# The scan's running sum moved from VectorE to accumulating DMAs issued by GpSimd

## The chip, the cores and the metric

The kernel runs on one core of one Trainium2 chip. The metric is device time in microseconds (us); the kernel before takes 1465.73 us, the median of three runs between 1462.96 and 1477.86. Engines are called as in the profile: PE (TensorE matmul), PEld (its weight loads), DVE (VectorE), ACT (ScalarE), POOL (GpSimd), SP (the engine that issues the loads).

## What is computed

The reference is a stack of eight layers on `x` of 4 x 256 tokens x 256 features. Each adds its output to `x`: context attention, an NF4 feed-forward, a 16-head attention against `ctx` with normed queries and keys, a layer of experts, a state-space scan, a 16-head causal attention followed by experts, a second scan, and a ternary feed-forward. The scan reads only `ctx` and a gate made from `x`, so its 16 states can be worked out long before the layer that needs them:

```python
def step(state, inp):
    d, b, c, u = inp
    dA = jnp.exp(d[..., None] * A)                      # A: 256 x 16
    state = state * dA + (d * u)[..., None] * b[:, None, :]
    y = jnp.einsum('bdn,bn->bd', state, c)              # sum over the 16 states n
    return (state, y)
...
y = y + D[None, :, None] * x                            # the running sum starts from D * u
```

## The kernel before

The kernel is written engine by engine: each class (`ContextHeads`, `CausalLayer`, ...) has a method for each engine, and the order of the instructions on an engine is the order in which the method issues them. Engines wait for each other only through semaphores, which the program counts by hand (`wait_ge`, `then_inc`). Nothing reorders anything.

Two of the layers are **head stages**: `KeyNormedHeads` (the attention against `ctx`; "key stage" below) and `CausalHeads` ("causal stage"). Both run a loop over 16 heads, index `j`. In each turn of the loop PE projects head `j`, turns and mixes the attention weights of head `j-1`, and makes the scores of head `j`; ACT evicts and exponentiates, DVE takes row maxima, inverts sums and copies from PSUM, POOL makes the low halves of split weights (`split`, L1048; `split_qk`, L1403; `split_v`, L1408) and, in the key stage, squares the queries (L1059).

Each head stage has a **guest**: a `Scan` whose 16 states are worked off beside the 16 heads, state `n` in turn `j = n`. The 256 channels are two halves, `e = 0` and `e = 1`, each 128 partitions x 1024 tokens in f32 (512 KB). For a state and a half there are five steps:

- `decay_step` (L572, ACT): `exp(a * delta)` into `decay[e]`
- `feed_step` (L582, POOL): `du * B` into `fed[e]`; it waits until the scan of the state before has read `fed[e]`
- `scan_step` (L589, DVE): the recurrence over the tokens, into `state[e]`
- `weigh_step` (L596, DVE): `state[e] *= C`, in place
- `sum_step` (L602, DVE): `y[:, e] += state[e]`, then counted on the semaphore `y_added`

There is one `state[e]` for each half, so the scan of state `n+1` may not start before the sum of state `n` has read it: `scan_step` waits on `y_added`. `B` and `C` of a state come by one 1 MB load into `bc[n % 2]` (`load_rows`, L563, SP), which is issued once both halves of the state two before it are weighed. `vector_begin` (L552) starts `y` as `D * u`, and `end_sums` waits for the last sum at the end of the stage.

On DVE a turn of the loop is: scan (half 0), inverts (L989, or L1357) and adds of an earlier head's output, weigh and sum (half 0), scan (half 1), copies of the turned weights (L999, or L1382), weigh and sum (half 1), in the key stage the key norms (L1028), copies of the mixed values (L1034, or L1390), row maxima (L978, or L1351). On POOL it is, in the key stage: feed of the next state (half 0), the two query squares, feed (half 1), the split of the next head's weights. In the causal stage: feed (half 0), `split_qk` of the next head, feed (half 1), and in odd turns `split_v`. ACT divides the exponentials by their sums (L907, or L1313) after the inverts.

Of the kernel before, what the change touches and what calls it, by code (L numbers as in the profile page):

```python
# [6 lines left out]
ALU = mybir.AluOpType  # L7
# [362 lines left out]
class Scan:  # L370
# [16 lines left out]
    def __init__(self, core, name, free, in_banks, x_banks, dt_banks, y=None):  # L387

        self.c, self.name, self.free = core, name, free
        self.in_banks, self.x_banks, self.dt_banks = in_banks, x_banks, dt_banks  # L390
        c = core
        c.place(c.SCAN_AT)
        self.decay = [c.carve([P, BATCH, SEQ]) for _ in range(self.EC)]
        self.fed = [c.carve([P, TOK]) for _ in range(self.EC)]
        self.state = [c.carve([P, TOK]) for _ in range(self.EC)]
        self.bc = [c.carve([P, 2, TOK]) for _ in range(2)]
        end = c.at
        assert end == c.SCAN_AT + c.SCAN_SCRATCH
        c.place(c.SCAN_AT)
        self.pre = c.carve([P, self.EC, TOK])  # L400
        self.small = c.carve([P, self.EC, TOK])
        self.in_w = c.carve([P, self.DI])
        self.taps = c.carve([P, self.TAPS, self.DI])
        self.x_w = c.carve([P, self.EC, 40])
        self.dt_w = c.carve([self.RANK, self.DI])
        self.dbl = c.carve([40, TOK])
        c.place(max(end, c.at))
        self.u = c.carve([P, self.EC, TOK])
        self.delta = c.carve([P, self.EC, TOK])
        self.du = c.carve([P, self.EC, TOK])  # L410
        self.y = self.u if y is None else y
        self.cols = c.carve([P, self.EC, 24])
        self.exp_a = c.carve([P, self.EC, self.STATES])
        self.a = c.carve([P, self.EC, self.STATES])
        self.bc_dram = c.scratch(name + "_bc_dram", [2 * self.STATES, TOK])
        n = self.STATES * self.EC
        (self.loaded, self.taps_ready, self.in_ready, self.conv_copied, self.u_ready,
         self.dbl_ready, self.dbl_copied, self.bc_stored, self.pre_ready, self.dt_ready, self.abs_ready,
         self.small_ready, self.series_begun, self.series, self.a_ready, self.zeroed, self.bc0_loaded, self.bc1_loaded,
         self.decay_ready, self.fed_ready, self.scan_ready, self.weighed_ready, self.y_added), self.past = c.signals(  # L420
            "scan", loaded=80, taps_ready=1, in_ready=4, conv_copied=4, u_ready=2, dbl_ready=2,
            dbl_copied=2, bc_stored=16, pre_ready=4, dt_ready=4, abs_ready=2, small_ready=2, series_begun=2, series=2 * 11,
            a_ready=2,
            zeroed=2, bc0_loaded=4 * n, bc1_loaded=4 * n, decay_ready=n, fed_ready=n, scan_ready=n,
            weighed_ready=n, y_added=n + 2)


    def sync_load(self, sp):
# [120 lines left out]
    def vector_begin(self, dve):  # L549
        dve.wait_ge(self.series, 2 * self.SERIES_STEPS + self.past["series"])  # L550
        for e in range(self.EC):
            dve.tensor_scalar(self.y[:, e, :], self.u[:, e, :], self.cols[:, e, 6:7], None,  # L552
                              ALU.mult).then_inc(self.y_added, 1)
            dve.memset(self.decay[e][:, :, 0:1], 0.0).then_inc(self.zeroed, 1)


# [26 lines left out]

    def scan_step(self, dve, n, e):
        if n:
            dve.wait_ge(self.y_added, 2 * n + 1 + e + self.past["y_added"])
        dve.wait_ge(self.decay_ready, 2 * n + e + 1 + self.past["decay_ready"])
        dve.wait_ge(self.fed_ready, 2 * n + e + 1 + self.past["fed_ready"])
        dve.tensor_tensor_scan(self.state[e][:, :], self.decay[e][:, :, :].rearrange("p b l -> p (b l)"),  # L589
                               self.fed[e][:, :], 0.0, ALU.mult, ALU.add).then_inc(self.scan_ready, 1)  # L590
# [5 lines left out]
        eng.tensor_tensor(self.state[e][:, :], self.state[e][:, :], self.bc[n % 2][:, 1, :],  # L596
                          ALU.mult).then_inc(self.weighed_ready, 1)

    def sum_step(self, dve, n, e):
        dve.wait_ge(self.weighed_ready, 2 * n + e + 1 + self.past["weighed_ready"])  # L600
        dve.wait_ge(self.y_added, 2 * n + e + 1 + self.past["y_added"])
        dve.tensor_tensor(self.y[:, e, :], self.y[:, e, :], self.state[e][:, :], ALU.add).then_inc(self.y_added, 1)  # L602

    def end_sums(self, dve):
        dve.wait_ge(self.y_added, 2 * self.STATES + 2 + self.past["y_added"])


class ScanLayer:
# [78 lines left out]
class KeyNormedHeads:  # L687
# [283 lines left out]
    def vector(self, dve):  # L971
        c, guest = self.c, self.guest
# [28 lines left out]
        for j in range(self.HEADS + 1):  # L1001
# [10 lines left out]
                invert(j - 1, 3)  # L1012
            if j < guest.STATES:
                guest.weigh_step(dve, j, 0)
                guest.sum_step(dve, j, 0)
                guest.scan_step(dve, j, 1)
            if j:
                copy_turned(j - 1, 0)
# [1 line left out]
                guest.weigh_step(dve, j, 1)  # L1020
            if j:
                copy_turned(j - 1, 2)
            if j < guest.STATES:
                guest.sum_step(dve, j, 1)
            if j < self.HEADS:
                for t in range(NH):
                    dve.wait_ge(*self.at("rms_ready", 3 * j + t + 1))
# [15 lines left out]
    def gpsimd(self, pool):  # L1043
        guest = self.guest

        def split(h):
            pool.wait_ge(*self.at("high_ready", h + 1))
            pool.tensor_tensor(self.low[h % 2], self.w[h % 2][:, 0:self.v_at], self.high[h % 2].bitcast(F32),  # L1048
                               ALU.subtract).then_inc(self.sems["low_ready"], 1)

        split(0)
        for e in range(2):
            guest.feed_step(pool, 0, e)
        for j in range(self.HEADS):
            if j + 1 < guest.STATES:
                guest.feed_step(pool, j + 1, 0)
            for t in range(NH):
                pool.wait_ge(*self.at(("p0_free", "p1_free")[t], (4, 3)[t] * j + 2))
                pool.tensor_tensor(self.q_sq[:, half(t)], self.q[:, half(t)], self.q[:, half(t)],  # L1059
                                   ALU.mult).then_inc(self.sems["q_squared"], 1)  # L1060
            if j + 1 < guest.STATES:
                guest.feed_step(pool, j + 1, 1)
            if j + 1 < self.HEADS:
                split(j + 1)

    def wait(self, eng):

# [3 lines left out]
class CausalHeads:  # L1071
# [272 lines left out]
    def vector(self, dve):  # L1344
        c, guest = self.c, self.guest
# [19 lines left out]
        for j in range(self.HEADS + 1):  # L1365
# [8 lines left out]
                invert(j - 1, 1)  # L1374
            if j < guest.STATES:
                guest.weigh_step(dve, j, 0)
                guest.sum_step(dve, j, 0)
                guest.scan_step(dve, j, 1)
            if j:
                for n in range(3):  # L1380
# [2 lines left out]
                                    c.bank[2 + n][:, :]).then_inc(self.sems["turned_copied"], 1)  # L1383
            if j < guest.STATES:
                guest.weigh_step(dve, j, 1)
                guest.sum_step(dve, j, 1)
            if j:
                for t in range(NH):
                    dve.wait_ge(*self.at("mixed", 2 * (j - 1) + t + 1))
# [8 lines left out]
    def gpsimd(self, pool):  # L1398
# [16 lines left out]
        for j in range(self.HEADS):  # L1415
            if j + 1 < guest.STATES:
                guest.feed_step(pool, j + 1, 0)
            if j + 1 < self.HEADS:
                split_qk(j + 1)
            if j + 1 < guest.STATES:  # L1420
                guest.feed_step(pool, j + 1, 1)
            if j % 2 == 1 and j + 1 < self.HEADS:
                split_v((j + 1) // 2)

    def wait(self, eng):

# [1388 lines left out]
```

## Time and profile before

| | us |
|---|---|
| median of three runs | 1465.73 |
| lowest and highest | 1462.96, 1477.86 |
| the profiled execution, device time | 1476.62 |
| its span, first to last instruction | 1474.8 |
| key stage, loop in steady state | 24.0 a head |
| causal stage, loop in steady state | 19.8 a head |

The profiled execution lies 10.9 us above the median, inside the spread of the runs; 1.8 us of its time lie outside the span. In the page an engine's busy share is an average over the whole span; what a stage is bound by is seen in its own stretch and in the chain of work that ended last, which is followed back from the last instruction through whatever released each step.

### The profile page before, as it was taken

To read this page: it belongs to the slowest core of one execution; us is meant where nothing else is said; L and a number is where in the kernel's file an instruction comes from. 1 tells how busy PE (TensorE), PEld (TensorE's weight loads), DVE (VectorE), ACT (ScalarE), POOL (GpSimd) and SP (SyncE) were. 2 spreads that over 40 slices of the span, in tenths; PEclk is the share of its full clock that TensorE was granted. 3 is DMA by queue.
4 is the path that set the end of the run, shared out by engine and by line. 5 is a ranking of instruction groups with operands and counts; after the bars stand their busy time and mean duration, and the time that the engine had idled before them with its cause. 6 is when DMAs were issued, how large, how long until landed. Compare 5 with 4: busy or idle time off the path is not lost.

```text
span 1474.8 us, 16162 instructions
## 1 busy us (share of the span) xinstructions
PE 1266.2 (86%) x5469; PEld 907.5 (62%) x5469; DVE 1019.6 (69%) x1223; ACT 760.1 (52%) x1652; POOL 545.9 (37%) x314
## 2 busy tenths in 40 slices
PE   8897578999999997869758999999997799998565
PEld 4454266767676664358427777777765688886232
DVE  3769689888989883139749999999953433334544
ACT  3452467777767673433255666666633333332542
POOL 1205435454535330147315433344303455553000
PEclk9999779999999999879889999999996899998886
DMA  2000221212112101033021212222102443440000
GB/s 95 4 4 0 93 68 50 68 50 68 60 59 73 46 11 42 4 88 100 18 107 62 87 64 74 86 86 86 37 0 80 123 114 112 112 115 27 0 11 18
DMA packets 36325, 88.75 MB, mean 60 GB/s; under 512 B 6448, under 2 KB 12224, under 8 KB 35875
## 3 DMA queue, kind: packets, MB, share of 16 engines
q1 hardware_dynamic: 36259, 87.90, 19.2%
q8 instruction: 37, 0.61, 0.2%
q14 instruction: 29, 0.24, 0.1%
HBM read 86.38 MB, written 1.50 MB: 60 GB/s over the span
## 4 chain that ended last, share of the span: by engine, by line
PE 72%; DVE 13%; ACT 7%; issue 4%; DMA 2%; POOL 2%; SPq 0%; DVEq 0%; ACTq 0%; POOLq 0%
PE bank L1645 12%; PE bank L1662 7%; PE bank L846 6%; PE bank L1192 5%; PE bank L826 4%; PE bank L1259 4%; PE bank L856 4%; PE bank L786 4%; PE bank L1205 3%; PE bank L133 2%; PE bank L458 2%; PE bank L818 2%; PE bank L836 2%; PE bank L1247 2%; PE bank L1219 2%
## 5 line engine op out<-in xcount | busy, mean ns | idle before, releaser
L582 POOL TENSOR_TENSOR arena<-arena 128x1024 f32<-128x1024 f32 x64 | 181.7, 2841 | 259.3 <-DVE arena L589 246.8
L589 DVE TENSOR_TENSOR_SCAN arena<-arena 128x1024 f32<-128x1024 f32 x64 | 160.1, 2501 | 3.6 <-POOL arena L582 2.4
L1838 POOL TENSOR_TENSOR arena<-arena 128x512 f32<-128x512 f32 x68 | 95.6, 1411 | 88.9 <-DVE arena L1788 50.3
L596 DVE TENSOR_TENSOR arena<-arena 128x1024 f32<-128x1024 f32 x64 | 123.1, 1924 | 0.1
L1645 PE MATMUL bank<-h_high,w_high 128*128 128x512 f32 x272 | 109.0, 401 | 12.5 <-POOL w_low L1813 12.5
L1773 DVE TENSOR_TENSOR hidden_low<-arena,hidden_high 128x512 fp32r<-128x512 f32 x68 | 55.1, 846 | 89.8 <-ACT hidden_high L1708 89.5
L900 ACT ACTIVATE arena<-bank,arena 128x256 f32<-128x256 f32 x128 | 70.4, 566 | 76.3 <-DVE arena L983 76.3
L1645 PE MATMUL bank<-h_low,w_high 128*128 128x512 f32 x272 | 108.3, 398 | 0.0
L1645 PE MATMUL bank<-h_high,w_low 128*128 128x512 f32 x272 | 107.9, 397 | 0.0
L1788 DVE TENSOR_TENSOR arena<-arena,bank 128x512 f32<-128x512 f32 x68 | 46.1, 686 | 82.5 <-PE bank L1645 80.5
L846 PE MATMUL bank<-arena 128*128 128x256 f32 x256 | 85.5, 508 | 3.4 <-DVE arena L999 2.7
L1059 POOL TENSOR_TENSOR squares<-arena 128x512 f32<-128x512 f32 x32 | 64.0, 2003 | 43.8 <-ACT arena L919 43.8
L1662 PE MATMUL bank<-hidden_high,w_high 128*128 128x512 f32 x136 | 57.1, 420 | 26.3 <-DVE hidden_low L1773 11.9
L846 PEld LDWEIGHTS bank<-arena 128*128 128x128 f32 x256 | 66.0, 264 | 17.3 <-DVE arena L999 2.8
L1701 ACT ACTIVATE w_high<-arena 128x256 fp32r<-128x256 f32 x34 | 14.3, 420 | 119.1 <-PE bank L1662 119.1
L602 DVE TENSOR_TENSOR arena<-arena 128x1024 f32<-128x1024 f32 x32 | 71.0, 2218 | 1.1
L572 ACT ACTIVATE arena<-arena 128x1020 f32<-128x1020 f32 x64 | 69.5, 1135 | 2.6 <-DVE h_low L680 2.6
L1727 ACT ACTIVATE arena<-bank 128x512 f32<-128x512 f32 x68 | 39.8, 589 | 59.3 <-PE bank L1645 59.3
L1306 ACT ACTIVATE arena<-bank,arena 128x128 f32<-128x128 f32 (+1 forms) x128 | 51.9, 430 | 34.1 <-DVE arena L1351 34.1
L1645 PEld LDWEIGHTS bank<-h_high,w_high 128*128 128x128 f32 x272 | 52.8, 194 | 25.1 <-issue 13.9
L1813 POOL TENSOR_TENSOR w_low<-arena,w_high 128x512 fp32r<-128x512 f32 x34 | 51.1, 1506 | 44.1 <-ACT w_high L1695 43.7
L1403 POOL TENSOR_TENSOR w_low<-arena,w_high 128x512 fp32r<-128x512 f32 x16 | 23.6, 1472 | 115.7 <-ACT w_high L1284 115.7
(286 smaller groups left out, 3456.0 us busy)
## 6 DMA issues: line engine op xcount, KB each, us to landing
arena<-s_bc_dram SPq DMA_DIRECT2D x32, 1024.0 KB, 5.5
arena<-in_l2e_w_dram SPq DMA_DIRECT2D x25, 256.0 KB, 3.5
arena<-in_l_w_dram SPq DMA_DIRECT2D x16, 384.0 KB, 3.1
arena<-l2e_share_dram SPq DMA_DIRECT2D x22, 256.0 KB, 3.9
arena<-l1e_share_dram SPq DMA_DIRECT2D x18, 256.0 KB, 4.1
arena<-in_l_qk_dram SPq DMA_DIRECT2D x16, 256.0 KB, 5.8
arena<-in_l2e_w_dram SPq DMA_DIRECT2D x25, 128.0 KB, 3.2
arena<-in_l1e_w_dram SPq DMA_DIRECT2D x9, 256.0 KB, 3.8
```

The lines of the kernel that those rows point to most:

```text
L572: act.activation(self.decay[e][:, :, 1:], self.delta[:, e, :].rearrange("p (b l) -> p b l", b=BATCH)[:, :, 1:], ACT.Exp, scale=self.a[:, e ...
L582: pool.tensor_tensor(self.fed[e][:, :], self.du[:, e, :], self.bc[n % 2][:, 0, :], ALU.mult).then_inc(self.fed_ready, 1)
L589: dve.tensor_tensor_scan(self.state[e][:, :], self.decay[e][:, :, :].rearrange("p b l -> p (b l)"), self.fed[e][:, :], 0.0, ALU.mult, ALU. ...
L596: eng.tensor_tensor(self.state[e][:, :], self.state[e][:, :], self.bc[n % 2][:, 1, :], ALU.mult).then_inc(self.weighed_ready, 1)
L602: dve.tensor_tensor(self.y[:, e, :], self.y[:, e, :], self.state[e][:, :], ALU.add).then_inc(self.y_added, 1)
L846: mm = pe.matmul(bank[:, (b % 2) * SEQ:(b % 2 + 1) * SEQ], self.ctx_tok[:, 2 * b + k, :], self.probs_t[:, b, k * SEQ:(k + 1) * SEQ], start ...
L900: act.activation(self.probs[:, n, :], c.bank[2 + b][:, m * SEQ:(m + 1) * SEQ], ACT.Exp, bias=self.nbias[:, n:n + 1], scale=self.norm_scale ...
L1059: pool.tensor_tensor(self.q_sq[:, half(t)], self.q[:, half(t)], self.q[:, half(t)], ALU.mult).then_inc(self.sems["q_squared"], 1)
L1192: mm = pe.matmul(c.bank[t][:, :], w[:, at + k * P:at + (k + 1) * P], src[:, k, half(t)], start=i == 0, stop=i == len(terms) - 1)
L1645: mm = pe.matmul(c.bank[2 * t + g][:, :], (self.high, self.low)[a][s][:, (2 * g + k) * P:(2 * g + k + 1) * P], (c.h_high, c.h_low)[b][:, k ...
L1662: mm = pe.matmul(c.bank[4 + 2 * t + f][:, :], (self.down_high, self.down_low)[a][:, f * P:(f + 1) * P], (c.hidden_high, c.hidden_low)[b][: ...
L1838: pool.tensor_tensor(self.hidden[:, t, :], self.gated[:, t, :], self.row_share[s][:, half(t)], ALU.mult).then_inc(self.hidden_ready, 1)
```

## The change

The running sum leaves DVE. `sum_step` is now called by POOL and issues a DMA from `state[e]` to `y[:, e, :]` (SBUF to SBUF, 128 rows of 4 KB) that adds to its destination. It is issued at two new places of POOL's loop: half 0 after the query squares (key stage) or after the split of the next head's q and k weights (causal stage), half 1 at the end of the turn. POOL waits for the weighing and, on a semaphore for each half, for the landing of that half's sum before; `scan_step` on DVE waits for the landing too. Nothing else moves.

```diff
-        dve.tensor_scalar(self.y[:, e, :], ..., ALU.mult).then_inc(self.y_added, 1)
+        dve.tensor_scalar(self.y[:, e, :], ..., ALU.mult).then_inc(self.y_begun, 1)
...
     def scan_step(self, dve, n, e):
         if n:
-            dve.wait_ge(self.y_added, 2 * n + 1 + e + self.past["y_added"])
+            dve.wait_ge(*self.added(e, n))
...
-    def sum_step(self, dve, n, e):
-        dve.wait_ge(self.weighed_ready, 2 * n + e + 1 + self.past["weighed_ready"])
-        dve.wait_ge(self.y_added, 2 * n + e + 1 + self.past["y_added"])
-        dve.tensor_tensor(self.y[:, e, :], self.y[:, e, :], self.state[e][:, :], ALU.add).then_inc(self.y_added, 1)
+    def added(self, e, n):
+        return (self.y0_added, self.y1_added)[e], 16 * n + self.past[("y0_added", "y1_added")[e]]
+
+    def sum_step(self, pool, n, e):
+        pool.wait_ge(self.weighed_ready, 2 * n + e + 1 + self.past["weighed_ready"])
+        if n:
+            pool.wait_ge(*self.added(e, n))
+        else:
+            pool.wait_ge(self.y_begun, e + 1 + self.past["y_begun"])
+        pool.dma_start(self.y[:, e, :], self.state[e][:, :], accum_op=ALU.add).then_inc(
+            (self.y0_added, self.y1_added)[e], 16)
 
     def end_sums(self, dve):
-        dve.wait_ge(self.y_added, 2 * self.STATES + 2 + self.past["y_added"])
+        for e in range(self.EC):
+            dve.wait_ge(*self.added(e, self.STATES))
...  KeyNormedHeads.vector
                 guest.weigh_step(dve, j, 0)
-                guest.sum_step(dve, j, 0)
                 guest.scan_step(dve, j, 1)
...
-            if j < guest.STATES:
-                guest.sum_step(dve, j, 1)
...  KeyNormedHeads.gpsimd
                                    ALU.mult).then_inc(self.sems["q_squared"], 1)
+            guest.sum_step(pool, j, 0)
             if j + 1 < guest.STATES:
                 guest.feed_step(pool, j + 1, 1)
             if j + 1 < self.HEADS:
                 split(j + 1)
+            guest.sum_step(pool, j, 1)
...  CausalHeads.vector
                 guest.weigh_step(dve, j, 0)
-                guest.sum_step(dve, j, 0)
                 guest.scan_step(dve, j, 1)
...
                 guest.weigh_step(dve, j, 1)
-                guest.sum_step(dve, j, 1)
...  CausalHeads.gpsimd
                 split_qk(j + 1)
+            guest.sum_step(pool, j, 0)
             if j + 1 < guest.STATES:
                 guest.feed_step(pool, j + 1, 1)
             if j % 2 == 1 and j + 1 < self.HEADS:
                 split_v((j + 1) // 2)
+            guest.sum_step(pool, j, 1)
```

## Rows read from the trace of the kernel before

**Rows 1.** The page: busy time of each engine; the chain's shares by engine.

```profile
PE 1266.2 (86%) x5469; PEld 907.5 (62%) x5469; DVE 1019.6 (69%) x1223; ACT 760.1 (52%) x1652; POOL 545.9 (37%) x314
...
PE 72%; DVE 13%; ACT 7%; issue 4%; DMA 2%; POOL 2%; SPq 0%; DVEq 0%; ACTq 0%; POOLq 0%
```

**Rows 2.** Windows: from:to, us, busy PE, PEld, DVE, ACT, POOL, PE clock, DMA share, GB/s.

```profile
150.00:245.00 95.00, 67.82 (x247) 49.03 (x248) 74.51 (x75) 57.11 (x118) 43.13 (x19) 0.80 0.24 78
245.00:565.00 320.00, 301.35 (x1266) 220.00 (x1264) 284.46 (x348) 231.04 (x562) 139.85 (x62) 0.93 0.16 52
...
764.00:833.00 69.00, 57.03 (x290) 44.17 (x291) 61.33 (x51) 42.34 (x102) 32.40 (x15) 0.93 0.27 92
833.00:1087.00 254.00, 248.92 (x1396) 198.87 (x1395) 240.02 (x231) 157.92 (x423) 96.81 (x42) 1.00 0.20 68
```

**Rows 3.** The chain, a steady head of the key stage: start, us, what.

```profile
427.28 0.59 ACT centred L924
```

**Rows 4.** The chain, a steady head of the causal stage.

```profile
957.91 0.80 ACT arena L1313 x2
```

**Rows 5.** The line of the sum, both stages: duration in ns, minimum, median, maximum.

```profile
L602 DVE TENSOR_TENSOR parts<-parts,arena x32: 1216/2030/3258, 175.5 to 547.5; 128x1024 f32<-128x1024 f32 x32
L602 DVE TENSOR_TENSOR arena<-arena x32: 1224/1706/3307, 780.1 to 1080.2; 128x1024 f32<-128x1024 f32 x32
```

**Rows 6.** Timeline, one causal head, DVE, POOL, ACT: start, us, instruction, [idle before].

```profile
951.26 0.15 DVE L1357 RECIPROCAL arena<-arena 128x4 f32<-128x4 f32 x1
...
961.71 3.28 DVE L602 TENSOR_TENSOR arena<-arena 128x1024 f32<-128x1024 f32 x1
...
968.89 2.28 DVE L589 TENSOR_TENSOR_SCAN arena<-arena 128x1024 f32<-128x1024 f32 x1
...
959.30 1.29 POOL L1403 TENSOR_TENSOR w_low<-arena,w_high 128x512 fp32r<-128x512 f32 x1 [5.47 <-ACT w_high L1284]
960.55 3.36 POOL L582 TENSOR_TENSOR arena<-arena 128x1024 f32<-128x1024 f32 x1
...
953.83 0.79 ACT L1313 ACTIVATE arena<-arena 128x128 f32<-128x128 f32 x2
```

**Rows 7.** Timeline, one key head, DVE, POOL and PE.

```profile
415.42 2.29 DVE L589 TENSOR_TENSOR_SCAN arena<-arena 128x1024 f32<-128x1024 f32 x1
...
423.61 2.79 POOL L1059 TENSOR_TENSOR squares<-arena 128x512 f32<-128x512 f32 x1 [0.19 <-ACT arena L919]
...
429.96 1.67 POOL L1048 TENSOR_TENSOR w_low<-arena,w_high 128x384 fp32r<-128x384 f32 x1 [0.27 <-ACT w_high L886]
...
417.42 0.80 PE L786 MATMUL bank<-hidden_high,w_high 128*128 128x512 f32 x1
```

**Rows 8.** Timeline, the first two heads of the key stage, DVE and PE.

```profile
183.74 3.26 DVE L602 TENSOR_TENSOR parts<-parts,arena 128x1024 f32<-128x1024 f32 x1
...
202.52 1.95 DVE L602 TENSOR_TENSOR parts<-parts,arena 128x1024 f32<-128x1024 f32 x1
...
189.12 6.63 PE L826 MATMUL bank<-centred,arena 128*128 128x256 f32 x16 [2.81 <-DVE centred L1028]
...
211.68 5.61 PE L846 MATMUL bank<-arena 128*128 128x256 f32 x16 [2.67 <-DVE arena L999]
```

**Rows 9.** Timeline, the first two heads of the causal stage, DVE, POOL and PE.

```profile
787.78 3.29 DVE L602 TENSOR_TENSOR arena<-arena 128x1024 f32<-128x1024 f32 x1
...
783.85 2.82 POOL L1403 TENSOR_TENSOR w_low<-arena,w_high 128x512 fp32r<-128x512 f32 x1 [1.54 <-ACT w_high L1284]
...
795.58 0.62 PE L1192 MATMUL bank<-h_high,w_high 128*128 128x512 f32 x1 [3.83 <-ACT arena L1325]
```

**Rows 10.** DMA issues: engine, op, count, KB each, median us from issue to landing.

```profile
arena<-s_bc_dram SPq DMA_DIRECT2D x32, 1024.0 KB, 5.5
...
ctx_t<-in_ctx_dram SPq DMA_DIRECT2D x1, 512.0 KB, 3.7
arena<-in_ctx_tok_dram SPq DMA_DIRECT2D x1, 512.0 KB, 5.3
```

More of the change, by code:

```diff
@@ L419, in __init__ @@
          self.small_ready, self.series_begun, self.series, self.a_ready, self.zeroed, self.bc0_loaded, self.bc1_loaded,
-         self.decay_ready, self.fed_ready, self.scan_ready, self.weighed_ready, self.y_added), self.past = c.signals(
+         self.decay_ready, self.fed_ready, self.scan_ready, self.weighed_ready, self.y_begun, self.y0_added,
+         self.y1_added), self.past = c.signals(
             "scan", loaded=80, taps_ready=1, in_ready=4, conv_copied=4, u_ready=2, dbl_ready=2,
@@ L424, in __init__ @@
             zeroed=2, bc0_loaded=4 * n, bc1_loaded=4 * n, decay_ready=n, fed_ready=n, scan_ready=n,
-            weighed_ready=n, y_added=n + 2)
+            weighed_ready=n, y_begun=2, y0_added=8 * n, y1_added=8 * n)
     def sync_load(self, sp):
@@ L552, in vector_begin @@
             dve.tensor_scalar(self.y[:, e, :], self.u[:, e, :], self.cols[:, e, 6:7], None,
-                              ALU.mult).then_inc(self.y_added, 1)
+                              ALU.mult).then_inc(self.y_begun, 1)
             dve.memset(self.decay[e][:, :, 0:1], 0.0).then_inc(self.zeroed, 1)
```

## The prediction

> **What bounds the kernel now.** I read the page first: PE is busy 86% of the span and DVE 69%, and the chain of work that ended last is PE for 72% and DVE for 13% [rows 1]. So DVE work can be worth something, but only where those 13% lie. The windows by stage find the place. In both head stages DVE looks nearly as full as PE: 284.46 of 320 us against 301.35 in the steady key stage, 240.02 of 254 against 248.92 in the steady causal stage [rows 2]. Full is not the same as late, so the next view is the chain inside one steady head. There it is PE from end to end, broken only by short ACT steps: in the key stage the logarithm that frees a projection bank (L924, 0.59 us), in the causal stage the last divide before the last transposes (L1313, 0.80 us) [rows 3, 4]. No DVE instruction stands in it. PE waits for ACT, ACT waits for PE, and DVE keeps up. The exceptions are the first two heads of each stage: there the windows show PE busy only 67.82 of 95 us and 57.03 of 69 us, with DVE at 74.51 and 61.33 [rows 2], and the timelines show PE waiting for DVE there [rows 8, 9].
>
> **What is removed.** 64 sums on DVE, 32 a stage. An undisturbed one takes 1.2 us, and the medians are 2.03 and 1.71 us [rows 5]. The long ones are waits, not work: the sum that starts at 961.71 lasts 3.28 us, to 964.99; POOL's feed runs from 960.55 to 963.91, and 964.99 is 1.08 us after that end, the length of the add itself [rows 6]. So a two-input DVE instruction and a two-input POOL instruction do not overlap in this trace; one stands until the other is through. Per steady head the change takes about two medians from DVE, 4.1 us in the key stage and 3.4 us in the causal stage, 16 x 7.5 = 120 us of busy time in all. None of it lies on the steady chain, so I price it there at nothing: what hides it is PE's own work. It would be worth something only if PE were to wait for DVE.
>
> **What it is worth at the starts.** Key stage, head 0: PE starts the scores at 189.12 after 2.81 us of waiting for the key norms (L1028), which stand on DVE right behind the second sum (183.74, 3.26 us) [rows 8]. Without that sum the norms come 3.26 us earlier, more than PE waited, so 2.8 us are won. Head 1: PE waits 2.67 us at 211.68 for a copy of turned weights (L999), and the chain of DVE steps ahead of it holds the sum at 202.52 of 1.95 us [rows 8]; between 1.95 and 2.67 us are won, and I take 2.2. Causal stage, head 1: PE waits 3.83 us at 795.58 for an eviction that stands on ACT behind the exponentials, and these wait for the row maxima, which stand on DVE behind the sum at 787.78 (3.29 us) [rows 9]. Up to 3.29 us could be won, but here the new wait bites (next part).
>
> **What is added.** On POOL, 64 DMA issues; on the DMA engines, 64 transfers of 512 KB that also read their destination; on DVE, a wait of each scan for the landing of its half's sum before. The trace of before has no DMA issued by POOL and no accumulating one, so I bound them. The issue: at least nothing, at most as long as POOL's longest regular instruction here, 3.36 us [rows 6]; I take 1 us, an estimate near the lower end because an issue touches no tile. The landing, counted from the issue: at least the 3.7 us of a plain 512 KB load; at most two plain passes one after the other, 2 x 5.3 = 10.6 us; I take 5.5 us, that of the 1024 KB load, because source and destination together are 1024 KB [rows 10]. From the moment POOL reaches the step to the landing I thus take 6.5 us, bounds 3.7 and 14.0.
>
> *The cover in the causal stage.* POOL reaches the half-0 step when the split ends, 959.30 + 1.29 = 960.59. The next scan of that half starts at 968.89: 8.3 us. Behind the scan on DVE are the inverts, two adds and the weighing; the first to be missed is the invert, which ended at 951.41 in the turn shown while ACT's divide started at 953.83, so 2.4 us more [rows 6]. ACT is on the chain, so from there each us is paid. Cover: 10.7 us against 6.5. Half 1 is issued at the end of the turn and has about as much. POOL itself never waits in the new step, since both weighings end before it gets there; behind it stand the feed and `split_v`, which are pushed back by the issue alone and are needed a turn later.
>
> *The cover in the key stage.* POOL ends the squares at 423.61 + 2.79 = 426.40, and the next scan of half 0 comes one period after 415.42, at 439.4: 13.0 us. The split behind the issue ends at 429.96 + 1.67 = 431.63 and PE needs it at 417.42 + 24.0 = 441.4, so the issue alone has 9.8 us [rows 7]. Both are well above 6.5 and 1. At the end of a stage half a turn or more without scan work lies between the last sum and `end_sums`; nothing is paid there.
>
> *The start of the causal stage.* POOL gets to the first sum there when the split ends, 783.85 + 2.82 = 786.67, or up to 1 us sooner since it waits less for DVE; plus 6.5 that is 792 to 793, and the scan of state 1, which stands right behind the row maxima, could start 3.29 us earlier than it did [rows 9]. So that scan gets most of the win taken back; the exponentials still start sooner. I take 1 us of the 3.3, bounds 0 and 3.3.
>
> **A page weighed against the rows.** The rows show that DVE and POOL instructions exclude each other [rows 6], and not what a DMA issue on POOL does. The Trainium skill, page SBUF — State Buffer, section “SBUF: two separate sides”, says that a DMA issued from GpSimd can stand still because its descriptors cannot be written while DVE holds the shared port pair; by its account that is so for DVE's 2-port modes, while a two-input DVE instruction collides only with a GpSimd instruction that reads SBUF, which the 3.28 us sum agrees with. By the same skill, page DMA: Bandwidth & Descriptors, section “Anatomy of one DMA — SWDGE (gpsimd) path”, a DMA takes about 2.0 us plus bytes over 436 GB/s, an estimate of 3.2 us for 512 KB; by it the causal start would win nearly its whole 3.3 us and the sum would be some 8 us, 1457 or 1458.
>
> **The sum.** 2.8 + 2.2 + 1 = 6 us less, the 120 us of DVE time notwithstanding. Against the profiled execution: 1476.6 - 6 = 1470.6. That execution lies 10.9 us above the median; from the median the same sum gives 1465.7 - 6 = 1459.7, and this is what I predict: 1460. With the bounds of the starts, 4.8 to 8.8 us, and some 0.3% between runs, this case alone spans 1452 to 1468.
>
> **Rivals.**
>
> *The landing comes too late (slower).* Place: the causal stage, half 0. The 1 MB load of B and C goes out as the second weighing ends, within a us or two of POOL's issue, and takes 5.5 us [rows 10]. If the sum has to stand behind all of it, 6.5 + 5.5 = 12.0 us pass the cover of 10.7 by 1.3, in 15 turns: 19.5 us, 1485. At the upper bound without that collision, 14.0, it is 3.3 x 15 = 50 us, 1510 after the gain at the key start. It decides from 10.7 us. For it: a read of the destination and a software issue that no row shows. Against it: the DMA engines are busy 20% of that stage [rows 2], and it takes a collision with the whole of that load, or a landing near the upper of two far bounds. Chance 0.25.
>
> *DVE was tighter than the chain shows (faster).* A PE wait with two causes shows one. Every PE wait on DVE, POOL or ACT at the two starts could shrink, not only the three that I priced; these windows lack 27 and 12 us of PE time [rows 2]. Were half of these 39 us to go, the kernel would take 1446. Against it: in the steady heads PE is busy 94% and 98% [rows 2] and no DVE step is on the chain. Chance 0.12.
>
> *The issue is held by DVE.* If POOL's issue cannot go on while a two-input DVE instruction runs, as POOL's arithmetic cannot, it waits up to a scan, 2.3 us [rows 6, 7]: 8.8 us in place of 6.5, still inside 10.7. The causal start then wins nothing: 1461, and 1465 if a held issue also holds DVE at the key start. The Trainium skill, page SBUF — State Buffer, section “SBUF: two separate sides”, has a hold of this kind as a rule for the 2-port modes; no run here shows it yet. Chance 0.08.
>
> **How the numbers follow.** My forecast has 0.55, the late landing 0.25, the tighter DVE 0.12, the held issue 0.08. About 1% is what a measurement of this kernel can tell from no change, that is 14.7 us. Faster by over 1% (below 1451) is the tighter DVE for the most part: 0.12. Slower by over 1% (above 1480) is the late landing with all but a little of it: 0.23. The rest is 0.65. The range reaches from 1448 to 1496: it leaves out some 0.07 below and some 0.12 above, where the landing is beyond 12 us.
>
> **What would show it.** Right: L602 gone from DVE and DVE's busy time down by over 100 us with the periods still 24.0 and 19.8 us; waits of PE at the key start gone; scans that start as soon as the row maxima are done; landings below 10.7 us. Wrong: an idle time ahead of L589 put down to a DMA in every causal head, or a longer causal period (a late landing); POOL idle time gone from the heads (a long issue); a shorter period in either stage (the tighter DVE).

## The result, and the profile after

The changed kernel takes 1477.87 us, median of 20 runs, against 1468.03 us for the kernel before beside it; the ratio of the two is 1.0053 with a 95% interval of 1.0028 to 1.0079. By the ratio it is 7.8 us slower (4 to 12), where 6 us less was forecast: a small difference, inside the range and inside the 1%, but on the other side. Its profiled execution takes 1477.69 us, with a span of 1475.9 us. Of the 20 runs of the kernel before, thirteen take 1461 to 1472 us and seven 1477 to 1480 us, and its profiled execution, 1476.62 us, is like the longer ones, so the spans of the two profiles differ by only 1.1 us.

The page after: busy times, the new queue, the chain's shares, and the DMA issues (KB each, median us to landing).

```profile
PE 1262.5 (86%) x5469; PEld 904.4 (61%) x5469; DVE 922.6 (63%) x1159; ACT 758.3 (51%) x1652; POOL 545.4 (37%) x378
...
q0 software_dynamic: 9216, 33.56, 12.4%
...
PE 69%; DVE 14%; ACT 6%; DMA 4%; issue 4%; POOL 2%; SPq 0%; DVEq 0%; ACTq 0%; POOLq 0%
...
arena<-s_bc_dram SPq DMA_DIRECT2D x32, 1024.0 KB, 6.8
parts<-arena POOLq DMA_DIRECT2D x32, 512.0 KB, 6.0
arena<-arena POOLq DMA_DIRECT2D x32, 512.0 KB, 5.7
```

DVE lost 97 us of busy time against [rows 1], and its share of the chain went from 13% to 14%, not down. It did not lose more because the weighings stand longer now: 155.3 us for the 64 of them, 123.1 before. The same windows as [rows 2], after:

```profile
150.00:245.00 95.00, 71.06 (x256) 51.07 (x255) 72.16 (x74) 58.69 (x127) 44.06 (x26) 0.81 0.40 109
245.00:565.00 320.00, 298.52 (x1244) 219.33 (x1243) 248.11 (x311) 223.92 (x539) 128.78 (x88) 0.91 0.39 94
764.00:833.00 69.00, 51.99 (x275) 40.37 (x274) 47.38 (x41) 42.07 (x91) 34.99 (x20) 0.95 0.51 133
833.00:1087.00 254.00, 248.94 (x1379) 197.27 (x1379) 193.03 (x206) 159.68 (x432) 102.79 (x68) 1.00 0.55 125
```

DVE has 36 us more room in the steady key stage, and PE is *less* busy there: 298.52 against 301.35 us. In the causal stage nothing moved. So the loss is in the steady key stage, the place that the prediction priced at nothing. By the starts of the weight mixing (L857 after, L846 before) from head 1 to head 15, 14 turns took 347.9 us after and 338.0 us before.

**What one steady key head shows.** The chain there has a DVE instruction in it now, and it had none in [rows 3]:

```profile
425.93 0.04 DVE arena L1010
425.96 0.57 issue
426.54 3.80 DVE arena L597
430.33 0.61 DVE arena L1010
430.95 0.04 issue
430.99 5.41 PE bank L857 x16
```

L1010 copies blocks of turned weights from PSUM, L597 is the weighing of half 1, and PE cannot mix before the second copy. The weighing took 3.80 us. The timeline of the same stretch, POOL, DVE and PE (start, us, instruction, [idle before]), tells why:

```profile
422.97 3.09 POOL L1067 TENSOR_TENSOR squares<-arena 128x512 f32<-128x512 f32 x2 [2.04 <-ACT arena L930]
426.00 0.86 POOL L611 DMA_DIRECT2D parts<-arena  x1
426.61 2.63 POOL L583 TENSOR_TENSOR arena<-arena 128x1024 f32<-128x1024 f32 x1
...
430.26 0.68 DVE L1010 COPY arena<-bank 128x512 f32<-128x512 f32 x1
...
428.64 1.95 PE L829 MATMUL bank<-ones_hd,squares 128*128 128x1 f32 x16 [1.26 <-ACT centred L935]
430.99 5.41 PE L857 MATMUL bank<-arena 128*128 128x256 f32 x16 [0.41 <-DVE arena L1010]
```

The weighing ends at 430.34, and that is 1.10 us after the end of POOL's feed (426.61 + 2.63 = 429.24), about the length of the work itself (the shortest weighing of this run takes 1.20 us): it stood behind the feed. Before, the order was the other way round:

```profile
426.37 3.33 POOL L582 TENSOR_TENSOR arena<-arena 128x1024 f32<-128x1024 f32 x1
...
426.07 1.41 DVE L596 TENSOR_TENSOR arena<-arena 128x1024 f32<-128x1024 f32 x1
427.41 0.68 DVE L999 COPY arena<-bank 128x512 f32<-128x512 f32 x1
...
429.72 5.39 PE L846 MATMUL bank<-arena 128*128 128x256 f32 x16
```

There the weighing was first and the feed stood behind it (3.33 us); the copy ended at 428.09, 1.63 us before PE mixed. The Trainium skill, page SBUF — State Buffer, section “SBUF: two separate sides”, says that the port pair of DVE and GpSimd is an exclusive lock and that whichever starts first has it for its whole instruction. The trace agrees that one stands until the other is through: 1.41 us for the weighing ahead of the feed, 3.80 us behind it. Which of the two started first it does not show: in the changed kernel the weighing's row starts 0.07 us before the feed's (426.54 and 426.61) and still ends after it, and in the kernel with the copies first (below) two weighings stand behind a feed whose row starts some 0.3 us after theirs.

**The starts.** In the key stage PE's waits for DVE fell from 2.81 and 2.67 us [rows 8] to 1.21 and 0.54 us, and head 1's mixing comes 3.1 us sooner after the first scan. In the causal stage the first output product comes 54.89 us after the first projection; before it was 53.98. Two late landings stand on the chain, as do the weighing and copies behind them. First the chain (start, us, what):

```profile
793.06 10.41 DMA arena<-arena
...
812.66 10.47 DMA arena<-arena
```

And DVE's timeline, where the scans wait:

```profile
803.50 2.29 DVE L590 TENSOR_TENSOR_SCAN arena<-arena 128x1024 f32<-128x1024 f32 x1 [4.57 <-DMA arena<-arena]
...
823.15 3.30 DVE L590 TENSOR_TENSOR_SCAN arena<-arena 128x1024 f32<-128x1024 f32 x1 [3.95 <-DMA arena<-arena]
```

These two are not outliers. The page's medians mix two kinds of landing: in the causal stage the 16 sums of half 0 land after 5.5 us at the median and 5.7 at the most, the 16 of half 1 after 9.9 and 10.9; in the key stage the medians are 4.5 and 7.2. The line of the issue, both stages together:

```profile
DMA to landing us min/median/max: 4.5/5.7/10.9
```

In the steady causal heads nearly all of this is covered: one scan there waits for a landing, 0.18 us at 940.41.

In sum 9.9 - 3.1 + 0.9 = 7.7 us, inside the interval of the ratio. That it meets the ratio so closely is luck in part: between the two profiles the rest of the span, outside these three stretches, is 6.6 us shorter after. Such stretches vary without the change. Behind the last output product of the causal stage nothing differs between the kernels of this document, and there the 14 profiles take 366.3 to 374.6 us. What carries the argument is the period of the heads, which the experiments switch on and off.

### The profile page after: what moved, and what is told of

It reads as the page before. It is cut to its first block, busy times and chain, and to the rows that moved or that the text cites. A ratio compares the mean times of both kernels' runs of the same rounds, so it can differ in the third digit from the quotient of the medians.

```text
span 1475.9 us, 16164 instructions
## 1 busy us (share of the span) xinstructions
PE 1262.5 (86%) x5469; PEld 904.4 (61%) x5469; DVE 922.6 (63%) x1159; ACT 758.3 (51%) x1652; POOL 545.4 (37%) x378
## 4 chain that ended last, share of the span: by engine, by line
PE 69%; DVE 14%; ACT 6%; DMA 4%; issue 4%; POOL 2%; SPq 0%; DVEq 0%; ACTq 0%; POOLq 0%
PE bank L1655 12%; PE bank L1672 7%; PE bank L857 6%; PE bank L1202 5%; PE bank L797 4%; DVE arena L597 4%; PE bank L1269 4%; PE bank L867 4%; PE bank L837 4%; PE bank L1215 3%; PE bank L133 2%; PE bank L459 2%; PE bank L1229 2%; PE bank L1257 2%; PE bank L2136 2%
## 5 line engine op out<-in xcount | busy, mean ns | idle before, releaser
L583 POOL TENSOR_TENSOR arena<-arena 128x1024 f32<-128x1024 f32 x64 | 163.7, 2559 | 259.7 <-DVE arena L590 228.5
L590 DVE TENSOR_TENSOR_SCAN arena<-arena 128x1024 f32<-128x1024 f32 x64 | 154.4, 2413 | 13.9 <-DMA arena<-arena 10.1
L597 DVE TENSOR_TENSOR arena<-arena 128x1024 f32<-128x1024 f32 x64 | 155.3, 2426 | 0.4 <-issue 0.3
L857 PE MATMUL bank<-arena 128*128 128x256 f32 x256 | 89.4, 525 | 5.5 <-DVE arena L1010 4.8
L857 PEld LDWEIGHTS bank<-arena 128*128 128x128 f32 x256 | 68.6, 274 | 21.4 <-DVE arena L1010 5.8
L1067 POOL TENSOR_TENSOR squares<-arena 128x512 f32<-128x512 f32 x32 | 51.0, 1610 | 42.9 <-ACT arena L930 42.9
L541 DVE SCALAR_TENSOR_TENSOR arena<-arena 128x1024 f32<-128x1024 f32 x36 | 63.8, 1814 | 0.0
```

The lines of the kernel that those rows point to most:

```text
L541: ins = dve.scalar_tensor_tensor(out=delta, in0=delta, scalar=c_k, in1=self.small[:, e, :], op0=ALU.add, op1=ALU.mult)
L583: pool.tensor_tensor(self.fed[e][:, :], self.du[:, e, :], self.bc[n % 2][:, 0, :], ALU.mult).then_inc(self.fed_ready, 1)
L857: mm = pe.matmul(bank[:, (b % 2) * SEQ:(b % 2 + 1) * SEQ], self.ctx_tok[:, 2 * b + k, :], self.probs_t[:, b, k * SEQ:(k + 1) * SEQ], start ...
```

## The experiments

Theory 1: POOL's issue in the key stage pushes the feed of half 1 in front of the weighing of half 1. Its rivals: late landings in the causal stage carry the loss (rival 1); DVE's having less to do makes the new order by itself, and the DMA has no part in it (rival 2); the transfers disturb the stage by their traffic (rival 3). Theory 2, of the 0.9 us at the causal start: the late landings there are a collision with the load of B and C. The ratios are against the kernel before, runs of the same chip. “Period” is that of an undisturbed key head, by the starts of the mixing in the timeline; “14 heads” is from head 1 to head 15 of the key stage; “causal start” is from the first projection of the causal stage to its first output product. The last three are from one profile each.

| kernel | ratio, 95% interval | period | 14 heads | causal start |
|---|---|---|---|---|
| before | 1 | 24.00 | 338.0 | 53.98 |
| after | 1.0053, 1.0028 to 1.0079 | 24.55 | 347.9 | 54.89 |
| key stage alone | 1.0083, 1.0050 to 1.0116 | 24.54 | 348.0 | 53.78 |
| causal stage alone | 1.0015, 0.9985 to 1.0044 | 23.97 | 337.7 | 52.06 |
| no sums | 0.9957, 0.9929 to 0.9985 | 23.97 | 337.1 | 47.54 |
| feed first | 0.9969, 0.9942 to 0.9996 | 23.98 | 337.5 | 51.75 |
| copies first | 0.9984, 0.9958 to 1.0009 | 23.96 | 337.1 | 54.95 |
| plain copy | one run | 24.28 | 342.2 | 49.33 |
| feed first, load held | 0.9914, 0.9884 to 0.9944 | 23.99 | 338.7 | 48.57 |
| feed first, three copies | 0.9798, 0.9766 to 0.9829 | 23.10 and 21.41 | 315.2 | 55.08 |
| before, three copies | 0.9887, 0.9850 to 0.9924 | 23.08 and 22.3 | 322.1 | 53.80 |
| feed first, three copies, load held | 0.9782, 0.9756 to 0.9807 | 23.11 and 21.40 | 313.5 | 48.33 |
| feed first, four copies, load held | 0.9661, 0.9637 to 0.9685 | 20.93 and 22.61 | 299.8 | 48.20 |
| before, four copies | 0.9888, 0.9861 to 0.9916 | 22.29 | 316.1 | 53.80 |

**One stage at a time.**

```diff
-        scan3 = Scan(c, "s3", ...)
+        scan3 = Scan(c, "s3", ..., by_dma=False)
```

With `by_dma=False` a scan's sums are DVE's, at the old places. The first kernel has it for the causal stage's scan, as shown, the second for the key stage's.

> DMA sums in the key stage alone; in the causal stage the sums are back on DVE. Theory 1 (in the key stage POOL's issue of 0.86 us pushes the feed of half 1 in front of the weighing of half 1, which then waits for it): the whole loss is here, a period of 24.5 to 24.6 us against 24.0, the start 3 us shorter, in all about 7 us over the kernel before (ratio 1.005). Rival, late landings in the causal stage carry the loss: about 3 us faster than before (0.998).

> DMA sums in the causal stage alone; in the key stage the sums are back on DVE. Theory 1: key period back at 24.0 us, causal period 19.8 us as before, about 1 us lost at the causal start where the first two landings take 10.4 us: ratio 1.0005, no difference that can be told. Rival, late landings: about 8 us slower (1.005).

The key stage alone has the whole loss (24.54 us, 348.0 us), and the causal stage alone has none that can be told from nothing. Late landings do not carry it. Why the ratio of the key stage alone lies above that of the whole change, 1.0083 against 1.0053, is not shown; the intervals overlap.

**No sums at all.**

```diff
 KeyNormedHeads.gpsimd, CausalHeads.gpsimd
-            guest.sum_step(pool, j, 0)
...
-            guest.sum_step(pool, j, 1)
```

> The running sum is left out altogether in both stages, on DVE and as DMA (the part left out: y += state * C). Theory 1: without POOL's issue the feed of half 1 comes as early as before, so the key period is 24.0 us; both starts are shorter, by 3 us in the key stage and by 1 to 3.3 us in the causal stage: 4 to 7 us faster than before (0.995 to 0.997). Rival 2 (the new order of the weighing and the feed comes from DVE's having less to do, not from the DMA): key period 24.5 us here too, and 3 to 6 us slower than before (1.002 to 1.004). Rival 3 (the transfers themselves disturb the stage): like theory 1.

The period is 23.97 us: taking the sums off DVE does no harm by itself. But the timeline of a head corrects the theory (POOL, DVE, PE):

```profile
416.65 2.35 POOL L583 TENSOR_TENSOR arena<-arena 128x1024 f32<-128x1024 f32 x1
...
417.16 2.93 DVE L595 TENSOR_TENSOR arena<-arena 128x1024 f32<-128x1024 f32 x1
420.01 0.68 DVE L1008 COPY arena<-bank 128x512 f32<-128x512 f32 x1
...
419.26 1.95 PE L827 MATMUL bank<-ones_hd,squares 128*128 128x1 f32 x16 [1.26 <-ACT centred L933]
421.07 5.39 PE L855 MATMUL bank<-arena 128*128 128x256 f32 x16
```

The feed goes ahead of the weighing here too, with no issue anywhere. So the order comes from the sums' leaving: before, the second square took 2.79 us [rows 7] because a scan that started late, after a sum, held it; now the two squares together take 3.09 us, POOL is ready sooner, and its feed is there first. What the weighing loses by that (2.93 us in place of 1.41) is hidden: the copy ends at 420.69, and PE starts to mix at 421.07. From the copy's end to the mixing takes 0.05 us where PE waits for it (430.94 to 430.99 in the changed kernel), so 0.33 us are to spare. The issue adds 0.87 us to the feed's end (median of the 32 issues) and passes that by 0.54 us; the period is longer by 0.55 us than before and by 0.58 us than without sums.

**The feed ahead of the issue, in the key stage.**

```diff
-            guest.sum_step(pool, j, 0)
             if j + 1 < guest.STATES:
                 guest.feed_step(pool, j + 1, 1)
+            guest.sum_step(pool, j, 0)
```

> The changed kernel, but in the key stage POOL runs the feed of half 1 ahead of the issue of the sum of half 0; the same transfers, issued about 3 us later. Theory 1: the key period falls back to 24.0 us, 7 to 10 us faster than the changed kernel, that is about 2 us faster than before (0.998 to 1.000). Rival 3 (the transfers themselves disturb the stage): the period stays at 24.5 us and the time at 1.005.

The same 64 transfers, the period back at 23.98 us, and the kernel faster than before by 0.3%. PE mixes without a wait for DVE:

```profile
421.28 1.95 PE L829 MATMUL bank<-ones_hd,squares 128*128 128x1 f32 x16 [1.26 <-ACT centred L935]
423.09 5.39 PE L857 MATMUL bank<-arena 128*128 128x256 f32 x16
```

The place of one 0.86 us issue in POOL's order decides between a loss and a small gain. The traffic is not the cause.

**The other side of the same wait.** POOL as in the changed kernel; DVE copies both blocks before the weighing.

```diff
             if j:
                 copy_turned(j - 1, 0)
-            if j < guest.STATES:
-                guest.weigh_step(dve, j, 1)
...
                 copy_turned(j - 1, 2)
+            if j < guest.STATES:
+                guest.weigh_step(dve, j, 1)
```

> The changed kernel, but in the key stage DVE copies both blocks of turned weights (0 and 2) ahead of the weighing of half 1 rather than around it; POOL and the transfers as in the changed kernel. Theory 1 (PE waits 0.41 us because the second copy stands behind a weighing that stands behind the feed): the copy no longer stands there, so the key period is 24.0 us although the weighing still runs as late, and the time falls by 7 to 10 us to 0.997 to 1.000 of before. Rival 3 (the transfers disturb the stage): 24.5 us and 1.005.

Period 23.96 us. The weighing still ends 1.09 us after the feed, but PE no longer waits for it. The ratio's interval still holds 1; the causal start is as late as in the changed kernel (54.95 us), which may be why.

**A plain copy in place of the adding one.**

```diff
-        pool.dma_start(self.y[:, e, :], self.state[e][:, :], accum_op=ALU.add).then_inc(
+        pool.dma_start(self.y[:, e, :], self.state[e][:, :]).then_inc(
```

> The changed kernel with transfers that copy state to y without adding (the part left out: y += state * C, y keeps the last state). It measures what the adding costs a transfer: if the read of the destination counts, the landing falls from 5.7 to 6.0 us towards the 3.7 us of the plain 512 KB load; if not, it stays. The key period stays at 24.5 us by theory 1, since POOL's issue is the same; by rival 3 it falls.

This gave a dose that had not been planned. The line of the issue (ns, minimum, median, maximum), the page's landings, and the timeline of one head (DVE, PE):

```profile
L611 POOL DMA_DIRECT2D parts<-arena x32: 530/591/720, 182.3 to 546.9; - x32
```

```profile
parts<-arena POOLq DMA_DIRECT2D x32, 512.0 KB, 3.5
arena<-arena POOLq DMA_DIRECT2D x32, 512.0 KB, 3.2
```

```profile
423.25 3.52 DVE L597 TENSOR_TENSOR arena<-arena 128x1024 f32<-128x1024 f32 x1
...
427.44 5.34 PE L857 MATMUL bank<-arena 128*128 128x256 f32 x16
```

The landings fell, as they should if the read of the destination counts (by halves the medians are 2.9 and 5.0 us in the key stage, 3.2 and 7.4 us in the causal stage). Neither theory had expected 24.28 us. But the issue of a plain copy takes 0.59 us and not 0.87, the weighing 3.52 us and not 3.80, and 0.59 - 0.33 = 0.26 us is the longer period again (0.28 measured). Issue 0, 0.59 and 0.87 us give periods of 23.97, 24.28 and 24.55 us: the length of the issue, less the 0.33 us that it had to spare, is the loss, to within 0.05 us. The middle dose is a single run.

**The load of B and C held until the sum has landed**, in the causal stage, on top of the feed first.

```diff
     def load_rows(self, sp, n, landed=False):
+        if landed:
+            sp.wait_ge(*self.added(1, n - 1))
```

> The kernel with the feed ahead of the issue in the key stage (ratio 0.997), and in the causal stage the load of B and C goes out only when the sum of half 1 of the state before has landed. Theory 2 (the late landings at the causal start are a collision with this load): the sums of states 0 and 1 land within 5.5 to 6.5 us in place of 7.5 to 10.5, the waits of the scans at the start fall from 4.3 and 1.7 us to below 1 us, and the stage's start is up to 4 us shorter; the load itself comes 5 to 8 us later, which the feed of the next state can feel. If the landing is slow by itself: waits as before.

The waits of two of the first scans in DVE's timeline, and the page's landings:

```profile
789.45 2.29 DVE L592 TENSOR_TENSOR_SCAN arena<-arena 128x1024 f32<-128x1024 f32 x1 [0.50 <-DMA arena<-arena]
...
811.78 2.29 DVE L592 TENSOR_TENSOR_SCAN arena<-arena 128x1024 f32<-128x1024 f32 x1 [1.37 <-DMA arena<-arena]
```

```profile
arena<-s_bc_dram SPq DMA_DIRECT2D x32, 1024.0 KB, 6.0
...
arena<-arena POOLq DMA_DIRECT2D x32, 512.0 KB, 4.6
```

All 32 sums of the causal stage now land in 4.5 to 5.3 us; with the feed first alone half 0 took 5.5 us at the median, and half 1 took 9.8, 11.2 at the most. The stage's 16 loads take 5.7 us at the median, not 8.6 (the page's 6.0 and 8.4 count the key stage's loads too, which are not held), and the start takes 48.57 us, not 51.75. So the late landings of the causal stage were a collision with this load, in half 1 of nearly every head. The waits of the first scans were expected below 1 us; they are 0.50, 0.37, 1.37 and 1.67 us, against 1.43, 4.26, 1.70 and 1.73 with the feed first alone. The five kernels with DMA sums there and the load untouched show 51.75 to 55.08 us for that start, so one profile says its length only roughly; but the three with the held load and the one with plain, short transfers lie below all of them, at 48.2 to 49.4 us. What the held load is worth in time is less sure: 0.55% here (0.9969 to 0.9914) and 0.16% on top of three copies (0.9798 to 0.9782), both with intervals that touch or overlap, where the starts are 3.2 and 6.8 us shorter, 0.2% and 0.5%.

**DVE's freed time put to use.** PE still waits 1.26 us a head for ACT's logarithm, behind ACT's copies of turned weights. The copies go to DVE one by one, with and without the DMA sums.

```diff
 KeyNormedHeads.scalar
-                for b in (1, 3):
+                for b in (1,):
...  KeyNormedHeads.vector, ahead of the weighing of half 1
                 copy_turned(j - 1, 2)
+                copy_turned(j - 1, 3)
```

That is three copies on DVE; with four, ACT's loop is gone and block 1 is copied on DVE as well.

> The kernel with the feed ahead of the issue, and in the key stage DVE's freed time is used: three of the four copies of turned weights (0, 2 and 3) are on DVE ahead of the weighing of half 1, and ACT keeps one (1). In each head PE waits 1.27 us for ACT's logarithm, which stands behind ACT's two copies (0.6 us each). Theory: that wait falls by 0.6 us a head, the period to 23.4 us, about 9 us less than with the feed first alone (ratio 0.991). Rival: PE then waits as long for the copies on DVE (period 24.0 us, 0.997) or longer.

> The kernel before (sums on DVE) with the same move of a third copy to DVE. If DVE's time in the key stage is worth nothing even for more copies: like the kernel with DMA sums and the third copy, a period of 23.4 us. If the sums that stay on DVE are in the way: 24.0 us or longer, ratio 1.000 to 1.01.

> DMA sums with the feed ahead of the issue, the third copy of turned weights on DVE, and the load of B and C held until the sum of half 1 has landed. The two gains were 12 us (load held, 0.991 against 0.997) and 25 us (third copy, 0.980 against 0.997) by medians; at the causal start the profiles show 3 us for the held load and in the key stage 23 us for the third copy. If they add: 0.974 to 0.979.

> The same with all four copies of turned weights on DVE, none on ACT. ACT's chain to the logarithm loses another copy of 0.5 us, so PE's last 0.40 us of waiting goes and more heads run the mixing at 3.70 us in place of 5.39: period 21.4 to 22.5 us, up to 15 us less than with three copies (0.964 to 0.975). Rival: PE waits for the copies on DVE instead, no gain or a loss (0.975 to 0.985).

> The kernel before, sums on DVE, with all four copies of turned weights on DVE. If DVE has room for them even with the sums: the gain of three copies (0.989) or more. If DVE is now full: PE waits for DVE's row maxima or copies, 0.99 to 1.01.

Three copies gave more than expected on both sides, since PE's wait fell to 0.40 us and every second or third mixing came at full clock (below). With the DMA sums the third copy was worth 1.7% (0.9969 to 0.9798) and the fourth another 1.2%; the kernel before gained 1.1% by the third and nothing by the fourth (0.9887, 0.9888). Whether the gains of the held load and of the third copy add, as was tried, is not shown: 0.9782 lies inside the range expected, but cannot be told from 0.9798. The window 250 to 520 us of the key stage with four copies, first with the sums on DVE (columns as in [rows 2]):

```profile
250.00:520.00 270.00, 259.59 (x1159) 189.35 (x1158) 265.65 (x338) 198.61 (x484) 126.20 (x60) 0.98 0.18 60
```

Then with DMA sums and the load held:

```profile
250.00:520.00 270.00, 267.92 (x1197) 197.52 (x1195) 225.43 (x331) 203.03 (x502) 119.46 (x82) 0.97 0.48 109
```

With the sums on it DVE is busy 265.65 of 270 us, and the chain of a head is DVE's alone from one scan to the next: it is the bound. The fourth copy bought nothing in time there, though in its profile the 14 heads are 6.0 us shorter than with three. Without the sums PE is the bound, at 267.92. That kernel takes 1417.52 us, 3.4% less than before and 34 us less than the one with four copies and DVE sums (1451.71): 16 us of it in the 14 heads, by the table, 4.3 us between the first scan and head 1's mixing, 5.6 us at the causal start; the rest is not placed.

## Why the prediction was wrong, step by step

- **Bound of the steady stages: right.** PE bounded both; the DVE time taken away bought nothing there, as said, and the causal stage's period did not move. The sign asked for over 100 us less on DVE; it is 97, as the longer weighings gave 32 us back.
- **The step that failed: “behind it stand the feed and `split_v`, which are pushed back by the issue alone and are needed a turn later”.** That sentence was about the causal stage; in the key stage the issue was held only against the split, with 9.8 us of cover. What was not asked is what else the feed holds. The prediction had itself read in [rows 6] that a two-input POOL instruction and a two-input DVE instruction exclude each other, and it used that rule for DVE's sum but not for the feed that the new issue moves. The weighing behind the feed, and PE's copy behind the weighing, had 0.33 us, not 9.8. So the steady key stage, which has no term in the sum, lost 0.55 us a head, 9.9 us in the 14 heads. The second half of the same error: with a sum gone from DVE, POOL's squares are no longer held so long, so the feed and the weighing change their order. That alone costs nothing, as the runs without sums and with the feed first show; the issue ahead of the feed with the sums still on DVE was not run. The prediction's sign of being right, a key period of 24.0 us, failed; none of its signs of being wrong named a longer one there.
- **Its price.** The 14 heads take 11.9 us more than 14 x 24.0. Four of them mix for 6.6 to 6.8 us instead of 5.4, 1.2 to 1.35 us each, 5.1 us in all; the other 6.7 us are twelve turns of about 0.54 and one of 0.26. The kernel before has one such head and 2.0 us in all above 14 x 24.0, which leaves the 9.9. Turns of over 25 us number 4, 4 and 2 in the three profiles where PE lost time to the copy, and 0 or 1 in before and in the five others with a period near 24.0 us. That the waits bring them on is argued from these counts, not shown.
- **Key start: right mechanism, mis-sized.** 3.1 us won, not 5.0. The key norms stood behind the sum before; now they stand behind the feed that POOL starts meanwhile, and the two take 5.82 us in place of 2.15, so PE still waits 1.21 of its 2.81 us. The win was counted as the whole wait, with nothing late next. Where the order was mended it did come: from the first scan to head 1's mixing the kernels with the feed first and with the copies first take 36.4 and 36.5 us, 5.4 to 5.5 less than before.
- **Causal start: wrong sign, by the half that was not asked about.** 0.9 us lost in place of 1 us won. The prediction priced the landing of half 0 alone, and that one came as sized: 5.59 us, with a wait of 1.44 us. Half 1 was passed over with “about as much” cover. It is half 1 that stood behind the load of B and C, the slower rival's mechanism: 10.41 and 10.47 us, near the upper bound of 10.6, with the scans waiting 4.57 and 3.95 us at the start, where they follow at once. The rival put the collision in half 0 of the steady turns. There half 0 goes out 1.2 us ahead of the load and takes 5.5 us; it is half 1, 2.1 to 3.4 us behind the load, that takes up to 10.89 us, and the cover held by little, with 0.18 us of waiting in all. With the load held the start takes 48.57 us, 5.4 less than before. The sign itself rests on one profile: of the five with these sums and the load untouched, three take 54.89 to 55.08 us and two 51.75 and 52.06, about 2 us less than before.
- **The other terms.** The issue took 0.86 to 0.87 us (estimate 1). The landing's medians, 5.7 and 6.0 us, are near the estimate of 5.5 by luck: they lie between 4.5 to 5.5 us for half 0 and 7.2 to 9.9 us for half 1. The 0.3% allowed between runs was too little (1460.94 to 1479.82 us in 20 runs before), and with it 4.8 to 8.8 us less reach to 1465, not 1468. The issue was not held by DVE: one at 789.76 took 0.86 us in the middle of a weighing that ran from 788.76 to 790.90. The rival of the held issue falls with it. The Trainium skill, page SBUF — State Buffer, section “SBUF: two separate sides”, has such a hold for DVE's 2-port modes only, and with two-input instructions the trace agrees. Nor does an issue hold DVE: in the kernel with four copies and DMA sums 13 weighings of the key stage start beside or within an issue and take 1.21 us each.
- **The faster rival** had the right instinct in one thing: freed DVE time is worth something, but only after other work is moved onto it.

## What to carry to other kernels

When an instruction is added to an engine's order, follow not only who waits for the instructions it delays, but also whom those instructions hold through a shared lock; read the spare time there, which was 0.33 us a head in a stage where DVE was idle for 72 of 320 us. Here the DMA issue had to stand behind the instruction that contends, not ahead of it. Split a median of landings by what issues them before a cover is called enough: 5.7 us was 5.5 for one half and 9.9 for the other. Taking work off an engine that is not the bound paid little until the room was filled: the same DMA sums cost 0.5%, won 0.3% in another order, and won some 2.3% (0.9661 against 0.9888) with four copies in their place and the load held.

## What the runs showed of the hardware

- **The adding has a price at both ends.** From SBUF to SBUF, 512 KB: an accumulating DMA takes 0.86 us of POOL to issue and lands in 4.5 us at the least, 4.6 us at the median where the load is held off it; a plain one takes 0.59 us and lands in 2.8 us at the least, 2.9 us at the median of half 0 in the key stage. The Trainium skill, page DMA: Bandwidth & Descriptors, section “Anatomy of one DMA — SWDGE (gpsimd) path”, gives 2.0 us plus bytes over 436 GB/s, an estimate of 3.2 us: the plain copy comes within 0.3 to 0.4 us of it, the accumulating one lies 1.4 us above it.
- **Two transfers in flight slow each other.** In the causal stage, with the feed first, the sums of half 1, issued 0.3 to 3.4 us behind the 1 MB load, go from 4.6 us (load held) to 9.8 us at the median and 11.2 at the most; the load goes from 5.7 to 8.6 us.
- **PE's clock in the mixing.** In the steady key stage the 16 mixing matmuls take 5.39 us in most heads, and 3.70 us in every second head once PE's wait ahead of them, for the logarithm, is 0.40 in place of 1.26 us. Windows over one of each, from the kernel with three copies and DMA sums; the column before the last two is the granted clock:

```profile
407.78:411.30 3.52, 3.52 (x18) 3.13 (x18) 2.65 (x3) 2.81 (x5) 1.96 (x2) 1.00 1.02 165
...
429.19:434.40 5.21, 5.21 (x18) 4.31 (x18) 2.65 (x3) 2.81 (x5) 1.96 (x2) 0.67 1.00 215
```

A mean of 0.67 is part of the stretch at 1.2 GHz, and 1.00 all of it at 2.4 GHz. So the shorter wait came with a gain beyond its own length: 1.69 us more in each such head. Why it comes back in every second head and not in all was not tried; with the wait gone altogether (four copies) it is two heads in three or three in four.
